# Gate and aggregate products of a graph network from rounded halves, gate by gate

## What was changed

W_ih, W_hh, W2, the transposed sums, the aggregate and the transposed nodes are each split into a rounded upper half (ScalarE, a copy) and the rest (VectorE, a subtraction; W2's on GpSimd). The aggregate and the gates are then upper x upper, upper x lower and lower x upper in the rounded type. The gate weights are loaded in six parts of 1 MB and split in place. The jobs run gate by gate over all node tiles (all r, all hn, all in, all z), and r, hn and n are kept in x1. The composes stand at other places in the list, one fewer of them before the relational products. The counts are formed ahead of the last unit's sums and split too. The messages' halves (Mhi, Mlo) and w_lo now lie in the space of the gate weights.

```diff
+PARTS = (("WihT", 0), ("WhhT", 0), ("WhhT", 2), ("WihT", 2), ("WihT", 1), ("WhhT", 1))
...
-    for n in range(NT):
-        jobs.append((("r", n), "A"))
-        if n < NT - 1:
-            jobs.append(composed.pop(0))
-        jobs.append((("z", n), "A"))
-        if n == NT - 1:
-            jobs.append(composed.pop(0))
-        jobs.append((("hn", n), "V"))
-        if n < NT - 1:
-            jobs.append(composed.pop(0))
-        jobs.append((("in", n), "V"))
-    jobs += [(("xT", 0, n), "V") for n in range(NT - 2)]
+    compose()
+    jobs += [(("RT", n), "V") for n in range(NT)]
+    jobs += [(("agg", o, h), "V") for o in range(KT) for h in range(2)]
+    compose()
+    for n in range(NT):
+        jobs.append((("r", n), "A"))
+        if n in (1, 3):
+            compose()
+    for n in range(NT):
+        jobs.append((("hn", n), "V"))
+        if n == 0:
+            compose()
+    for n in range(NT):
+        jobs.append((("in", n), "V"))
+        if n in (0, 3):
+            compose()
+    for n in range(NT):
         jobs.append((("z", n), "A"))
+        if n in (1, 3):
+            compose()
+        if n >= 2:
+            jobs.append((("xT", 0, n - 2), "V"))
...
+                if name == ("r", 0):
+
+                    sp.wait_ge(bn_ready, 1)
+                    load_part(3)
+                if name == ("r", NT - 1):
+                    full(sp, name)
+                    load_part(4)
+                    load_part(5)
...
             pool.wait_ge(w_out, 16 * WT)
-            pool.wait_ge(x1_sum, 1)
-            for r in range(REL):
+            full(pool, ("hn", NT - 1))
+            load_w(0, 1, 1, w_lo, w_lo_in[1])
+            full(pool, ("in", NT - 1))
+            for r in (1, 0):
                 load_w(0, r, 0, w_hi, w_hi_in)
-            load_w(0, 1, 1, w_lo, w_lo_in[1])
-
-            full(pool, ("in", NT - 1))
             load_w(0, 0, 1, w_lo, w_lo_in[0])
...
+            dve.wait_ge(sums_done, UNITS + 2)
+            dve.wait_ge(cnt_full, 1)
+            halves_of = [(ps[0:4, 6 - q, 0:HALF], cnt[:, q * HALF:(q + 1) * HALF]) for q in range(2)]
+            for q, (raw, into) in enumerate(halves_of):
+                dve.tensor_reduce(flagf[:, q:q + 1], raw[0:1], AX.X, ALU.max)
+                step(dve.tensor_copy(into, raw))
...
+            def split_part(i):
+
+                dve.wait_ge(part_hi_ready, i + 1)
+                dve.tensor_tensor(part_lo[i], part_raw[i], part_hi[i].bitcast(F32), ALU.subtract
+                                  ).then_inc(part_ready, 1)
...
-                    for k in range(KT):
-                        mm = pe.matmul(bank[:, 0:HALF], W2T[:, k, o * P:(o + 1) * P], RT[:, k, cols],
-                                       start=False, stop=(k == KT - 1))
+                    pe.matmul(bank[:, 0:HALF], b2[:, o * P:(o + 1) * P], cnt[:, cols], start=True, stop=False)
+                    terms = [(a, w, k) for a, w in ((xT_hi, W2_hi), (RT_lo, W2_hi), (xT_hi, root_lo)) for k in range(KT)]
+                    for i, (a, w, k) in enumerate(terms):
+                        mm = pe.matmul(bank[:, 0:HALF], w[:, k, o * P:(o + 1) * P], a[:, k, cols],
+                                       start=False, stop=(i == len(terms) - 1))
...
-                    parts = [(aggT, WihT)] * (kind != "hn") + [(xT, WhhT)] * (kind != "in")
-                    for i, (a, w) in enumerate(parts):
-                        for k in range(KT):
-                            mm = pe.matmul(bank, a[:, k, m * P:(m + 1) * P], w[:, k, cols], start=False,
-                                           stop=(i == len(parts) - 1 and k == KT - 1))
+                    parts = {"r": (0, 1), "hn": (2,), "in": (3,), "z": (4, 5)}[kind]
+                    for i in parts:
+                        if m == 0:
+                            pe.wait_ge(part_ready, i + 1)
+                        if i == 1:
+                            pe.wait_ge(x_lo_ready, m + 1)
+                        hi, lo = (agg_hi, agg_lo) if PARTS[i][0] == "WihT" else (x_hi, x_lo)
+                        terms = [(a, w, k) for a, w in ((hi, part_hi[i]), (hi, part_lo[i]), (lo, part_hi[i]))
+                                 for k in range(KT)]
+                        for j, (a, w, k) in enumerate(terms):
+                            mm = pe.matmul(bank, a[k][:, m * P:(m + 1) * P], w[:, k], start=False,
+                                           stop=(i == parts[-1] and j == len(terms) - 1))
```

More of the change, by code:

```diff
@@ L80, with compose @@
 GATHERS = 2 * UNIT
+PARTS = (("WihT", 0), ("WhhT", 0), ("WhhT", 2), ("WihT", 2), ("WihT", 1), ("WhhT", 1))
 def plan_jobs():
[L85 to L93, removed]
+    composed = [("w", layer, tile) for layer in range(2) for tile in range(WT)][EARLY:]
+    jobs = []
+    def compose():
+        if composed:
+            jobs.append((composed.pop(0), "V"))
+    compose()
+    jobs += [(("RT", n), "V") for n in range(NT)]
+    jobs += [(("agg", o, h), "V") for o in range(KT) for h in range(2)]
+    compose()
     for n in range(NT):
         jobs.append((("r", n), "A"))
-        if n < NT - 1:
-            jobs.append(composed.pop(0))
-        jobs.append((("z", n), "A"))
-        if n == NT - 1:
-            jobs.append(composed.pop(0))
-        jobs.append((("hn", n), "V"))
-        if n < NT - 1:
-            jobs.append(composed.pop(0))
-        jobs.append((("in", n), "V"))
-    jobs += [(("xT", 0, n), "V") for n in range(NT - 2)]
+        if n in (1, 3):
[9 more added lines that the diff above has]
+    for n in range(NT):
+        jobs.append((("z", n), "A"))
+        if n in (1, 3):
+            compose()
+        if n >= 2:
+            jobs.append((("xT", 0, n - 2), "V"))
     for layer in range(2):
@@ L112, in plan_jobs @@
                 jobs.append((("M", layer, n, r), "V"))
-                if layer == 0 and (r, n) in W_AFTER_M and composed:
-                    jobs.append(composed.pop(0))
+                if layer == 0 and (r, n) in W_AFTER_M:
+                    compose()
         for n in range(NT):
@@ L119, in plan_jobs @@
                     jobs.append((("xT", 1, n - 1), "V"))
-                if composed:
-                    jobs.append(composed.pop(0))
+                compose()
         if layer == 0:
@@ L137, in __init__ @@
             self.drains[name] = (e, count[e])
-        split = [name for name, _ in self.list if name[0] in ("w", "xT", "M")]
+        split = [name for name, _ in self.list if name[0] in ("w", "RT", "agg", "xT", "M")]
         self.upper = {name: n + 1 + EARLY for n, name in enumerate(split)}
@@ L193, in gnn_kernel @@
             pass
-        Mhi = sb("Mhi", [P, NT, REL, H], F32R)
-        Mlo = sb("Mlo", [P, NT, REL, H], F32R)
-        w_lo = sb("w_lo", [P, REL, KT, H], F32R)
+        Xr = sb("Xr", [P, 14 * 1024], F32R)
+        Mhi, Mlo = ([Xr[:, at:at + REL * H].rearrange("p (r n) -> p r n", r=REL) for at in places]
+                    for places in ((0, 1024, 2048, 3072, 12288), (4096, 5120, 6144, 7168, 13312)))
+        w_lo = Xr[:, 8192:12288].rearrange("p (r k n) -> p r k n", r=REL, k=KT)
         with nc.sbuf_tensor("bn_rows", [P, KT, H], F32) as bn_rows:
@@ L200, in gnn_kernel @@
         work = X[:, 12032:14032]
-        iota = sb("iota", [P, RN], F16)
+        W2_hi = w_hi[:, 1]
+        with nc.sbuf_tensor("iota", [P, RN], F16) as iota:
+            pass
+        iota_r = sb("iota_r", [P, RN // 2], F32R)
         ident = sb("ident", [P, P])
@@ L226, in gnn_kernel @@
         wins = sb("wins", [1, UNITS], I32)
-        flagf = sb("flagf", [1, 1])
+        flagf = sb("flagf", [1, 2])
         flag = sb("flag", [1, 1], I32)
[L229 to L234, removed]
+        rows = bn[0:4, 0]
+        b2 = bn_r[0:4, 1]
+        gate_rows = [[rows_of[:, r].rearrange("p (k n) -> p k n", k=KT) for r in range(REL)] for rows_of in (W2T, bn)]
+        dump = [part.rearrange("p (k n) -> p k n", k=KT) for part in (W2T[:, 3], iota[:].bitcast(F32)[:, 0:H])]
         bias = sb("bias", [P, 2, H], F32R)
@@ L273, in gnn_kernel, with k_rows @@
         drowf = X[0:ET, 14032:14160]
[L275 to L279, removed]
+        def k_rows(at):
+            return at.rearrange("p (k n) -> p k n", k=KT)
+        part_at = (0, 4096, 8192, None, 0, 4096)
+        part_raw = [bn_rows[:] if at is None else k_rows(X[:, at:at + KT * H]) for at in part_at]
+        part_lo = [w_hi[:, 0] if at is None else k_rows(Xr[:, at:at + KT * H]) for at in part_at]
+        part_hi = [w_hi[:, 1] if at is None else k_rows(Xr[:, at + KT * H:at + 2 * KT * H]) for at in part_at]
+        zed, spare = W2T[:, 2], W2T[:, 3]
+        agg_hi = [xT_lo[:, k] for k in range(KT)]
+        agg_lo = [Xr[:, 12288 + k * NP:12288 + (k + 1) * NP] for k in range(KT - 1)] + [iota_r[:]]
+        x_hi = [xT_hi[:, k] for k in range(KT)]
+        x_lo = [xT_low[:, k] for k in range(KT)]
         R_v = R[:, :].rearrange("p (m n) -> p m n", m=NT)
@@ L295, in gnn_kernel @@
         bias_ready = sem("bias_ready")
```

(178 more changed lines are left out.)

71 lines of the change are left out of this document (40 added, 31 removed).

## What the kernel has to compute

```python
m = relu(concat([h[src], edge_attr], 1) @ W1.T + b1) @ W2.T + b2
agg = segment_sum(m, dst, N)
gi = agg @ W_ih.T + b_ih                  # three gates side by side, r, z, n
gh = h @ W_hh.T + b_hh
r = sigmoid(i_r + h_r)
z = sigmoid(i_z + h_z)
n = tanh(i_n + r * h_n)
h_new = (1 - z) * n + z * h
x = layernorm(x + h + gamma * (h_new - mean) * rsqrt(var + eps) + beta)
...
w = einsum("rb,bio->rio", att, basis)     # once for each of two layers, 30 bases
out = segment_sum(gate * x[col] @ w[type], row) + x @ root + bias
...
```

## The kernel as it stood

| | |
|---|---|
| median of three runs | 549.94 us |
| the profiled execution | 549.58 us, span 547.7 us |
| TensorE (PE) busy | 516.2 us, 94% of the span |
| VectorE (DVE), ScalarE (ACT), GpSimd (POOL) busy | 271.3, 169.8, 117.5 us |
| gate products, L1209 | 240 records, 55.5 + 54.5 us busy |
| share of the chain that ended last | PE 85%, DMA 9% (basis 8%), DVE 3% |
| of that by line | L1209 18%, L1153 14%, compose L1023 10%, aggregate L1192 4% |
| granted TensorE clock | 0.986 of full speed, mean |

### One profiled run, no edit

How to read it: one execution, slowest core, us unless ns; L and a number is a source line. 1 busy time by engine, 2 the same in 40 slices (tenths; PEclk the granted TensorE clock), 3 DMA queues, 4 the chain that set the end, 5 groups by cost and what they waited for, 6 DMA issues and landing times.

```text
span 547.7 us, 6522 instructions
## 1 busy us (share of the span) xinstructions
PE 516.2 (94%) x2091; PEld 276.8 (51%) x2092; DVE 271.3 (50%) x632; ACT 169.8 (31%) x320; POOL 117.5 (21%) x148
## 2 busy tenths in 40 slices
PE   7999689999999988999999997999889999999996
PEld 2443144545545455533333331343556678787774
DVE  5877689898988942041504224151542321333223
ACT  0898563333433341160301211031243110232000
POOL 0001437676766300000000620000300290000000
PEclk9899899999999998999999998999999999999999
DMA  8849987787777619937988899793989490200011
GB/s 267 348 156 372 401 304 218 235 290 250 261 238 256 194 26 404 413 128 315 345 335 315 302 362 380 263 345 122 300 311 426 148 249 20 78 1 0 20 39 39
DMA packets 30713, 129.77 MB, mean 237 GB/s; under 512 B 4736, under 2 KB 8784, under 8 KB 25937
## 3 DMA queue, kind: packets, MB, share of 16 engines
q1 hardware_dynamic: 15360, 95.67, 45.3%
q0 software_dynamic: 11520, 29.37, 18.8%
q10 hardware_dynamic: 3792, 4.22, 2.4%
HBM read 118.23 MB, written 11.01 MB: 236 GB/s over the span
## 4 chain that ended last, share of the span: by engine, by line
PE 85%; DMA 9%; DVE 3%; issue 2%; ACT 1%; DVEq 0%; SPq 0%; ACTq 0%
PE ps L1209 18%; PE ps L1153 14%; PE ps L1092 13%; PE ps L1023 10%; DMA basis<-in_basis 8%; PE ps L1248 8%; PE ps L1099 5%; PE ps L1100 4%; PE ps L1192 4%; PE ps L1007 3%; PE ps L996 3%; PE ps L1048 2%; PE ps L1189 1%; PE ps L1223 1%; DMA X<-in_tab 0%
## 5 line engine op out<-in xcount | busy, mean ns | idle before, releaser
L1092 PE MATMUL ps<-X 128*128 128x512 f32 x160 | 73.7, 603 | 0.0
L592 ACT ACTIVATE rhi<-x 128x512 fp32r<-128x512 f32 x80 | 47.9, 631 | 74.8 <-DVE x L812 72.8
L1023 PE MATMUL ps<-basis,sel 128*32 128x512 f32 x512 | 61.6, 616 | 9.2 <-DMA basis<-in_basis 8.3
L514 POOL DMA_INDIRECT X<-u_rows,esrc x40 | 41.7, 1042 | 82.8 <-DMA u_rows<-X 51.9
L1209 PE MATMUL ps<-X,R 128*128 128x512 f32 x120 | 55.5, 605 | 0.0
L1209 PE MATMUL ps<-X,xT 128*128 128x512 f32 x120 | 54.5, 596 | 0.0
L523 POOL DMA_DIRECT2D w_hi<-w_layer x32 | 17.0, 681 | 162.0 <-DMA w_layer<-ev 162.0
L819 DVE SCALAR_TENSOR_TENSOR rlo<-x,rhi 128x512 fp32r<-128x512 f32 x80 | 51.4, 683 | 0.5 <-ACT rhi L592 0.5
L514 POOL DMA_INDIRECT x_sb<-u_rows,esrc x40 | 41.9, 1049 | 19.1 <-DVE x L812 12.7
L1092 PEld LDWEIGHTS ps<-X 128*128 128x128 f32 x160 | 29.0, 192 | 28.5 <-issue 28.2
L1023 PEld LDWEIGHTS ps<-basis,sel 128*32 128x32 f32 x512 | 14.8, 112 | 47.7 <-issue 33.8
(11 more groups left out here) (181 smaller groups left out, 687.8 us busy)
## 6 DMA issues: line engine op xcount, KB each, us to landing
basis<-in_basis SPq DMA_DIRECT2D x30, 2048.0 KB, 11.0
w_layer<-ev SPq DMA_DIRECT2D x13, 512.0 KB, 11.6
X<-in_eaT SPq DMA_DIRECT2D x20, 256.0 KB, 3.6
basis<-in_basis SPq DMA_DIRECT2D x8, 512.0 KB, 4.6
w_hi<-w_layer POOLq DMA_DIRECT2D x32, 128.0 KB, 5.7
w_lo<-w_layer POOLq DMA_DIRECT2D x32, 128.0 KB, 4.3
X<-in_WihT SPq DMA_DIRECT2D x1, 3072.0 KB, 10.0
X<-in_WhhT SPq DMA_DIRECT2D x1, 3072.0 KB, 17.0
```

The costliest lines, as they stand in the source:

```text
L514: nc.gpsimd.indirect_dma_start(gat[e % GATHERS], None, t["u"][:, :], bass.IndirectOffsetOnAxis(ap=esrc[:, e:e + 1], axis=0)).then_inc(gat_ ...
L592: nc.scalar.activation(rhi[:, u % 2, s], pre[:, s], ACT.Relu).then_inc(hi_ready, 1)
L1023: mm = pe.matmul(bank[32 * g:32 * g + 32], sel[:, layer, s], basis[:, c % SLOTS, g, s2], start=(s == 0), stop=(s == 3), tile_position=(0, ...
L1092: pe.matmul(ps[:, EA_BANKS[s]], eaT[:, u % 2, s * P:(s + 1) * P], W1bT, start=True, stop=True).then_inc(ea_done, 1)
```

## Measured

New time over old: 0.9563, so faster.

The changed kernel takes 526.41 us, the median of four runs (525.63 to 528.86), against 552.29 us for the kernel before, the median of four runs (549.44 to 555.89), of which the 549.94 us above is the median of the first three. The ratio is 0.9563, with a 95% interval of 0.9509 to 0.9617. The profiled span fell from 547.7 to 524.3 us, by 23.4 us.

What follows compares the result with a forecast made beforehand. The prediction took TensorE's matmuls as the bound from the aggregate to the last gate. Its terms, -24 - 8 + 2.5 + 12, came near -18 us; it took 531 us, range 520 to 541, faster by over 1% at 0.92.

Steps and rivals of the forecast that it cites:

- Gate products: In the gates, 120 float32 products become 360 rounded ones at 0.227 us each: 106 us to 82, minus 24 us.
- Waiting for basis loads: At the gates' composes, 2 to 4 us of waiting for basis at several, about 12 us more than before.
- six to eight gaps of 9 to 13 us between composes: Work between composes in the new job order, against about 11 us of float32 work in the old.
- The fear of the DMA: Every compose waits for a load as long as 17.19 us; splits stall the aggregate; about 555 us; slower by over 1% 0.03.
- Aggregate and its preparation: Aggregate bank from 3.08 to about 2.1 us, minus 8 over eight; counts and RT lower halves on VectorE before it, plus 2.5.
- that split as hidden: The splits of the weights, W2's among them, were expected to be mostly hidden; no size given.

## Review

### Why the prediction was right, and which of its terms were not

The main cause is the price of a product on TensorE. A float32 gate product of 512 columns cost 0.88 us; three rounded products cost 0.71 us in the longer jobs and 0.74 in the shorter. With the products put back to float32, in the new order and with all else as changed, the kernel took 543.11 us instead of 526.41, and its gates 145.44 us instead of 130.34. So 15.1 of the 25.6 us that the gates gained (155.92 to 130.34) are the price; the other 10.5 came with the new order and the new places of the composes, the jobs that build a tile of the relational weights from 4 MB of basis in two halves. The Trainium skill says of TensorE ("FP8 and Floating Point Precision", TensorE Precision Notes) that a true float32 product takes four passes through the array. The rows agree: 7.06 us for 8 float32 products is 0.88 us, 27.23 us for 120 rounded ones is 0.227, a factor of 3.9.

The forecast was 531 us, range 520 to 541; the kernel takes 526.41. It rested on four terms, which sum to -17.5 us and so from 549.94 to 532.4 (it took 531): 24 us less for the gate products, 8 less for the aggregate, 2.5 more for its preparation, 12 more of waiting for basis loads.

**Gate products, forecast -24 us: the mechanism right, the size 3.5 us too large.** Ten r and z jobs went from 7.06 to 5.68 us and ten hn and in jobs from 3.63 to about 2.96: 106.9 - 86.4 = 20.5 us. I had taken 0.227 us a product from a run of 120 without a break; in jobs of 24 and of 12, each started anew after a bias, it is 0.237 and 0.247 us. The gates as a whole gained 25.6 us: 20.5 by the products, 3.6 by a compose that left them, 1.4 by a compose half that before had run slowly after its wait (3.35 us instead of 1.92), 1.5 by a wait ahead of the first relational product that is gone, less 1.0 of added waits for the basis. These terms sum to 26.0; 0.4 stays unexplained.

**The compose that moved gave its 3.6 us back.** It runs in the output stage now, the last part of the first relational layer, which went from 41.98 to 45.49 us. The forecast had no term for it, and it cancels.

**Waiting for basis loads, forecast +12 us: measured +1.0 us in the gates (4.9 against 3.9), and this step failed.** The forecast read the chain's pieces of 17.19 and 13.71 us as time in which an unfinished load held TensorE. They were transfers under which TensorE went on computing. The timeline of the kernel before shows the idle time itself, in brackets, first at the longer and then at the shorter of the two:

```profile
332.83 1.92 PE L1023 MATMUL ps<-basis,sel 128*32 128x512 f32 x16
338.65 3.35 PE L1023 MATMUL ps<-basis,sel 128*32 128x512 f32 x16 [3.90 <-DMA basis<-in_basis]
...
413.70 1.92 PE L1023 MATMUL ps<-basis,sel 128*32 128x512 f32 x16 [0.97 <-DMA basis<-in_basis]
```

Of the 17.19 us TensorE was idle for 3.90, and of the 13.71 for 0.97. Between two composes stand not only two gate jobs but the first half of the compose itself, 1.92 us, before the second half is needed: about 14 us of work against loads of 13 to 16 us. So the waits are the small differences, 0.25 to 1.93 us each, where the forecast had 2 to 4. It also counted six to eight gaps of 9 to 13 us between composes. Two of the seven in the gates are longer, 16.9 and 15.6 us (284.63 to 301.53 and 320.37 to 335.97), and no wait stands at their ends.

**The fear of the DMA was right in kind, though: little is left to gain in the gates by cheaper products.** With two of every three gate products left out, some 54 us of TensorE's work at full clock, the kernel still took 522.75 us and its gates 125.03 instead of 130.34. The basis waits in the gates grew from 4.9 to 26.2 us, and the DMA engines were busy for 0.98 of the stretch, at 350 GB/s, against 0.97 and 342 GB/s in the changed kernel and 0.81 and 295 before. But the granted clock fell to 0.71 as well, and the slower work took back some 28 us of the 54. Whether the loads alone would hold the gates at 125 us is therefore not shown. The composes took 12.8 us longer than at full clock, so by my estimate from these rows the loads alone could allow anything between 112 and 125 us.

**Aggregate and its preparation, forecast -8 and +2.5 us: measured -6.1 and +5.4, so a net of -0.8 us instead of -5.5.** A bank of the aggregate fell from 3.08 to 2.30 us, not to the 2.1 forecast. The aggregate's start moved from 207.61 to 212.98 us. The largest part, 2.6 us, is GpSimd's subtraction for the lower half of W2, which held up a one-hot on VectorE, the comparison that builds a 0/1 matrix of the nodes (3.74 us instead of 0.68); with the subtraction left out the one-hot took 0.68 us and the next compose came 2.64 us sooner after it. The forecast counted that split as hidden. The rest is read from the traces alone. The matmuls that form the counts now stand ahead of the last sums, where they take 1.3 us; before, they ran while TensorE had to wait for the transposed sums in any case. From the last sums to the aggregate it is 1.8 us more (10.32 against 8.48): VectorE, busy without a gap from 204.85 to 212.5 us, forms the counts before it subtracts for RT. TensorE waits 4.83 us at the aggregate instead of 1.66, and after that wait the granted clock is 0.51 from 213 to 219 us. The first two banks take 4.03 and 3.11 us where the later ones take 2.30, 2.5 us lost; before, a slow first bank had lost 1.7.

This is the aggregate in the changed kernel: start, length, what, and idle time before it.

```profile
212.98 0.60 PE L1334 MATMUL ps<-iota_r,bn_r 4*128 4x320 f32 x1 [4.83 <-DVE RT_lo L1032]
213.51 1.44 PE L1337 MATMUL ps<-xT_hi,w_hi 128*128 128x320 f32 x4
...
222.75 0.85 PE L1337 MATMUL ps<-xT_hi,w_hi 128*128 128x320 f32 x4
```

Four products take 1.44 us just after the wait and 0.85 later.

That the total came out near the forecast is in part luck, because errors cancelled: 11 us too much for the loads, against 3.5 us too much gain from the products and 4.7 us too much from the aggregate. Some 3 us more came from what the forecast had no term for, the wait and the slow compose half that vanished. The forecast was a gain of 18 us; the span fell by 23.4.

What stays open is how much of the gain of the new order (145.44 us against 155.92 at the same float32 price) would remain with the old places of the composes. The rows put 3.6 us of it down to the compose that left, and the rest to waits that vanished and the clock after them; no run took the order apart.

### What to carry to other kernels

Three rounded products in place of one float32 product gain a fifth of TensorE's time in a stage that TensorE bounds (0.71 us against 0.88 here), if the splits lie beside it. Before summing the gain, take the bytes that the stage must load in any case and divide them by a rate already reached. Here 155.92 us at 295 GB/s are 46 MB, and at the 383 GB/s of one 25 us stretch of the kernel before they would take 120 us. By this estimate a faster TensorE had at most some 36 us of room, of which the change used 25.6. In the chain a DMA piece is the length of a transfer; what it costs is the idle time that the timeline shows in front of the instruction that waited.

### What the runs showed of the hardware that was not expected

A GpSimd tensor_tensor of 128 x 2048 float32 from SBUF took 4.57 us (185.75 to 190.32), and a VectorE one-hot of 0.68 us that began inside it ended only at 190.88. VectorE operations with one input in PSUM ran beside it at their usual length (three in 1.88 us from 185.34). The Trainium skill states this as a rule ("SBUF — State Buffer", Who interferes with whom): a VectorE instruction with two SBUF inputs contends with a GpSimd instruction that reads SBUF, and whichever comes second is blocked until the first has finished. This case agrees, with 3.74 us against 0.68 in each of three runs that have the subtraction, and the delay is gone when the subtraction is.

Leaving out work on TensorE did not shorten its busy time by as much, because the granted clock fell. With one product in three it waited 26.2 us for loads in the gates, which ran at 0.71 granted, and after a wait of 3.70 us a compose half of 1.92 us took 3.52. In the changed kernel, which waited 4.9 us, the gates ran at 1.00.
